# Attention and experts on one core: the second norm's moments moved up by one head, its scaling split three and one

### What is the reference?

```python
h = _layernorm(x, axis=-1) * (1 + ca) + sa
x = x + ga * _L0_attn_ref(h, ...)            # 8 x 512 x 256, 16 heads, causal
h = _layernorm(x, axis=-1) * (1 + cb) + sb   # the second norm
x = x + gb * _L0_ffn_ref(h, ...)             # 16 experts, 512 tokens each, and a shared expert
```

### What was edited?

VectorE's `moments2` is issued behind head 1 of the even unit instead of behind head 2. ScalarE scales blocks 0, 1 and 2 behind head 3 and block 3 behind head 4, instead of two and two. The semaphore `a_th` still counts once for each pair of blocks. In the last unit the four blocks are scaled together as they were.

```diff
-        def scale2(b, half):
+        def scale2(b, ks):
             e.wait_ge(g_rs2, b + 1)
             if b:
                 e.wait_ge(g_h2, 2 * b)
-            for k in (2 * half, 2 * half + 1):
+            for k in ks:
                 m = e.activation(th[:, k, :], X[:, b % 4, k, :], ACT.Identity, bias=nm2[:, k:k + 1], scale=rs2[:, k:k + 1])
-            m.then_inc(a_th, 1)
+                if k % 2:
+                    m.then_inc(a_th, 1)
...
-                    if k in (3, 4) and old2:
-                        scale2(b - 2, k - 3)
+                    if k == 3 and old2:
+                        scale2(b - 2, (0, 1, 2))
+                    if k == 4 and old2:
+                        scale2(b - 2, (3,))
...
                     if k == 6 and not new:
-                        scale2(NB - 2, 0)
-                        scale2(NB - 2, 1)
+                        scale2(NB - 2, range(4))
...
-                    if k == 2 and old2:
+                    if k == 1 and old2:
                         moments2(b - 2)
```

### What does the profiler show before the change?

One profiled execution on the slowest core, in us unless ns is written; L12 is line 12 of the kernel. 1 busy time (PEld: TensorE's weight loads), 2 busy tenths in 40 slices (PEclk: granted clock), 3 DMA queues, 4 the chain that ended last, 5 costly groups with the idle time before them and its releaser, 6 DMA issues.

```text
span 1137.7 us, 20773 instructions
## 1 busy us (share of the span) xinstructions
PE 1099.2 (97%) x6969; PEld 832.9 (73%) x6970; DVE 868.5 (76%) x2167; ACT 594.7 (52%) x1086; POOL 682.1 (60%) x776
## 2 busy tenths in 40 slices
PE   9899999999999998999899999999999999999996
PEld 4554655656656676888888888888888888888885
DVE  5687888888888597778887788877788777887662
ACT  2366777877877663222355444553445544445441
POOL 5244676686686564554967656565555665566544
PEclk9798999999999999999999999999999999999998
DMA  6544556767767544775355654556545564455621
GB/s 199 94 111 93 120 151 163 189 142 184 177 133 199 191 163 155 230 225 164 104 168 136 142 139 120 155 135 155 132 116 152 135 165 129 120 146 138 168 56 19
DMA packets 100329, 165.37 MB, mean 145 GB/s; under 512 B 18424, under 2 KB 65016, under 8 KB 98176
## 3 DMA queue, kind: packets, MB, share of 16 engines
q1 hardware_dynamic: 83600, 137.44, 43.2%
q0 software_dynamic: 14336, 25.70, 11.7%
q10 hardware_dynamic: 2288, 0.92, 0.5%
HBM read 103.71 MB, written 34.11 MB: 121 GB/s over the span
## 4 chain that ended last, share of the span: by engine, by line
PE 62%; POOL 9%; issue 9%; DVE 9%; ACT 4%; DMA 4%; ACTq 1%; SPq 0%; POOLq 0%; DVEq 0%
PE MB L587 14%; PE LB L587 13%; PE LB L679 4%; PE MB L972 4%; PE LB L972 4%; PE UB L587 4%; PE UB L717 4%; PE MB L973 2%; PE LB L973 2%; DVE junk L1384 2%; PE XB L587 2%; POOL out_y L2091 2%; POOL HTl L2014 1%; DVE HF L1736 1%; DVE OH L1709 1%
## 5 line engine op out<-in xcount | busy, mean ns | idle before, releaser
L2014 POOL TENSOR_TENSOR HTl<-HF,HTh 128x512 fp32r<-128x512 f32 x156 | 217.6, 1401 | 126.2 <-ACT HTh L1130 121.9
L1384 DVE CUSTOM_DVE_ANT_0 junk<-MB,MK 128x256 bf16<-128x256 f32 (+3 forms) x512 | 219.8, 486 | 52.7 <-PE MB L656 51.9
L1895 POOL TENSOR_SCALAR_AFFINE_SELECT P<-P 128x256 f32<-128x256 f32 x256 | 99.5, 412 | 122.1 <-ACT P L1069 121.9
L2091 POOL DMA_INDIRECT out_y<-EO,IDX x64 | 100.8, 1575 | 85.9 <-DVE EO L1849 72.4
L1141 ACT ACTIVATE SIL<-LB,gbT 128x512 f32<-128x512 f32 x64 | 43.9, 686 | 185.2 <-PE LB L587 185.1
L1067 ACT ACTIVATE P<-LB 128x768 f32<-128x768 f32 x128 | 103.7, 810 | 57.2 <-PE LB L679 57.1
L656 PE MATMUL MB<-KS,QS 48*128 48x256 f32 (+3 forms) x512 | 127.6, 359 | 5.2 <-DVE NM L1384 2.3
L1130 ACT ACTIVATE HTh<-HF 128x512 fp32r<-128x512 f32 x156 | 97.7, 627 | 65.9 <-DVE HF L1736 65.8
L679 PE MATMUL LB<-QS,KS 50*128 50x256 f32 (+3 forms) x512 | 123.6, 355 | 8.4 <-ACT P L1067 6.1
L679 PEld LDWEIGHTS LB<-QS,KS 50*128 50x128 f32 x512 | 77.8, 188 | 56.3 <-issue 29.7
L1736 DVE SCALAR_TENSOR_TENSOR HF<-MB,ubT,SIL 128x512 f32<-128x512 f32 x64 | 47.7, 745 | 63.8 <-PE MB L587 28.5
(11 more groups left out here) (327 smaller groups left out, 2948.1 us busy)
## 6 DMA issues: line engine op xcount, KB each, us to landing
WR<-in_gw SPq DMA_DIRECT2D x16, 1024.0 KB, 8.0
WR<-in_uw SPq DMA_DIRECT2D x16, 1024.0 KB, 5.0
WR<-in_dw SPq DMA_DIRECT2D x16, 1024.0 KB, 5.2
QS<-ST SPq DMA_DIRECT2D x96, 128.0 KB, 3.8
KS<-ST SPq DMA_DIRECT2D x93, 128.0 KB, 4.7
hD<-h SPq DMA_DIRECT2D x8, 1024.0 KB, 7.5
XT<-hD SPq DMA_DIRECT2D x7, 1024.0 KB, 8.1
X<-in_x SPq DMA_DIRECT2D x8, 512.0 KB, 4.5
```

What stands on the lines that cost most here:

```text
L1384: m = e.tensor_tensor_reduce(junk[:, o:o + w], MB[:, o:o + w], MK[:, 512 - w:512], 1.0, -3e38, ALU.add, ALU.max, NM[:, k // 4, 4 * (k % 4) ...
L2014: e.tensor_tensor(HTl[:, slot, :], hf_of(n)[:], HTh[:, slot, :].bitcast(F32), ALU.subtract).then_inc(g_ht, 1)
L2091: e.indirect_dma_start(out=out2, out_offset=bass.IndirectOffsetOnAxis(ap=IDX[x_ % 3][:, q:q + 1], axis=0), in_=EO[:, q, :], in_offset=None ...
```

### How fast was the old version?

| | before |
|---|---|
| time, median of 3 | 1140.28 us (1138.96 to 1144.3) |
| profiled execution, its own time | 1139.74 us |
| its span | 1137.7 us |
| mean granted TensorE clock | 0.981 of full speed |
| busy, whole span | TensorE 97%, VectorE 76%, GpSimd 60%, ScalarE 52% |
| busy from 242 to 286 us (44 us) | TensorE 42.69, VectorE 37.17, ScalarE 34.10, GpSimd 32.12 us |

### What was expected?

TensorE was taken to bound attention, except once per batch, when the chain of waits runs through VectorE, GpSimd and ScalarE. Gaining 0.4 to 0.5 us in six even units, 2.7 us off 1140.28, gave 1137.6 us, range 1134.0 to 1141.2.

### Did it help?

New time over old: 0.9976, so close to no change.

The changed kernel takes 1137.01 us (median of 20 runs, 1134.12 to 1142.42), against 1140.32 us (median of 20 runs, 1137.40 to 1144.30) for the kernel before in the same comparison. The ratio is 0.9976, with a 95% interval of 0.9966 to 0.9986, so the change is worth 1.6 to 3.9 us of the 1140.32, 2.7 us in the middle. The prediction was 1137.6 us.

The account below looks back on a forecast made before the run.

Parts of the forecast that it names:

- One scaling less brings head 5's exponential 0.54 us sooner, at most the 0.67 us of TensorE's wait: ScalarE behind head 4: one block left halves the scaling, so head 5's exponential starts about 0.54 us sooner, at most 0.67.
- GpSimd's 0.71 us of idle time pays for the third scaling, so head 4 starts about when it did: ScalarE behind head 3: moments a head sooner free GpSimd's 0.71 us, paying the extra 0.55 us; head 4's start stays.
- The 0.37 us of moments ahead of the maxima delay TensorE by up to 0.3 us, mostly hidden behind ScalarE: VectorE: 0.37 us of moments before head 2's maxima; up to 0.3 us delay, mostly hidden because ScalarE's scalings set exponential starts.
- 0.4 to 0.5 us in six even units, 2.7 us: Attention: 0.4 to 0.5 us gained per batch in six even units from the third batch on, 2.7 us or 0.24%.
- The prediction's 2.2 us in four places between 200 and 455 us: TensorE in attention: waits for exponentials held back by ScalarE's scalings, said to add up to 2.2 us.
- The slower outcome, three scalings that begin late while nothing comes back: Maxima delay carries through TensorE, late scalings hold head 5's exponential about 0.5 us: some 0.6 us six times, 1143.9 us.
- Nothing large from the stages after attention: Stages after attention keep their work, so nothing large was expected from them; no size given.

### Why was the prediction right?

**The main cause.** In the even unit of five batches TensorE waited 0.62 to 0.67 us for the exponential of head 5 (heads are counted from 0), because two scalings of the second norm (1.09 us) stood in front of it on ScalarE. The change takes one of the two away and puts it behind head 3, into idle time that opens there because VectorE's moments, and GpSimd's work on them, come sooner. TensorE's wait for exponentials between 132 and 355 us fell from 3.6 to 0.3 us, these five batches gained 0.47 to 0.65 us each at head 6, and the kernel went from 1140.32 to 1137.01 us, a ratio of 0.9976 [0.9966, 0.9986].

**Both halves are needed, except in the first such batch.** With only the moments moved, and the scaling two and two, the batches around 230, 280 and 320 us gained 0.13 to 0.17 us: ScalarE had the room behind head 3 and idled 0.50 us in it, while the pair of scalings still held head 5. With only the scaling split three and one they gained nothing (0.03 us at most): ScalarE still idled 0.91 us for GpSimd and then did three scalings, which pushed head 4 back by 0.48 us and so ate what head 5 got. With both, 0.47 to 0.50 us. The first batch, around 145 us, is another case: there the moments alone gave 0.67 us and both changes 0.65, where ScalarE did not idle for TensorE in front of head 4 and the split had no idle time to fill (a reading of that trace; no run tests it). Over all of attention from that batch on, the traces gain 2.28 us with both, 1.78 us with the moments alone and 0.10 us with the split alone; waits for transfers of maxima, at different places in each trace, are in these sums. The kernel times tell the halves from the whole less well: 1139.14 us (ratio 0.9992 [0.9976, 1.0008]) with the moments alone, 1139.65 us (0.9995 [0.9983, 1.0007]) with the split alone.

How far each start lies from where it was before, in the unit around 280 us, counted from head 2 of that unit (us; worked out from the timelines, negative is sooner):

| kernel | head 3 | head 4 | head 5 | head 6 |
|---|---|---|---|---|
| both changes | +0.26 | -0.17 | -0.61 | -0.49 |
| moments alone | +0.26 | -0.15 | -0.12 | -0.13 |
| split alone | 0.00 | +0.48 | 0.00 | -0.01 |
| both, moments computed twice | +0.53 | +0.10 | -0.35 | -0.22 |
| both, all four scalings behind head 3 | +0.26 | +0.24 | -0.62 | -0.49 |

**The sum, term by term.**

- *One scaling less brings head 5's exponential 0.54 us sooner, at most the 0.67 us of TensorE's wait.* Right in kind. It came 0.61 us sooner, of which 0.44 us arose between head 4 and head 5, and 0.49 us is left at head 6. The limit is real: the exponential now starts 0.04 us after the logits it reads. With all four scalings behind head 3 head 5 came no sooner (0.62 us), so the step has nothing more to give there.
- *GpSimd's 0.71 us of idle time pays for the third scaling, so head 4 starts about when it did.* Slightly too cautious: GpSimd's idle time is gone, three scalings took 1.59 us, and head 4 started 0.17 us sooner.
- *The 0.37 us of moments ahead of the maxima delay TensorE by up to 0.3 us, mostly hidden behind ScalarE.* The delay was sized well, 0.26 us at head 3. That it is hidden is the step that failed. In the unit around 280 us ScalarE and GpSimd are off the chain of waits after the change, and the chain runs through the moments into the maxima and on to TensorE. With the moments computed twice, 0.27 us more at head 3 came out as 0.27 us less gain at head 6, where the clock was full. That the first 0.26 us is paid as well is read from the chain; no run shows it by itself.
- *0.4 to 0.5 us in six even units, 2.7 us.* The trace has 0.47 to 0.65 us in five, 2.58 us. The sixth should not have been counted: in the trace before it has no such wait, and TensorE waits there for transfers of maxima, 0.32 and 0.63 us at two places and 0.98 us at one after the change. (The prediction's 2.2 us in four places between 200 and 455 us are three waits of 0.67 us behind a pair of scalings and one of 0.20 us at 383 us, which the change leaves as it was.) Over the whole of attention 2.28 us are gained from the first such batch on. So the early head 4, the price that was not hidden and a batch too many stand inside a sum that came out right; that it did so this closely is in part luck. The medians differ by 3.3 us, and the interval, 1.6 to 3.9 us, holds both.
- *The slower outcome, three scalings that begin late while nothing comes back.* The first half of it is the split alone, which lost 0.48 us at head 4 and got it back at head 5; it ended at no change, not slower.
- *Nothing large from the stages after attention.* In the two traces they took 733.7 us before and 733.9 us after.

**What stays open.** With all four scalings behind head 3 the batches at full clock matched those of the changed kernel, but the time was 1140.24 us with a wide interval, 0.9972 to 1.0009 of the kernel before. In its one trace a fall of the granted clock in the first of these batches cost 1.35 us; as the trace had come into it 1.10 us ahead, it was level with that of the changed kernel to 0.07 us by the end of attention. The 1.5 us that it was slower in the end arose nearly all behind attention, where nothing was changed: from the last head of attention to the end the six traces here, one of each kernel, take 733.7 to 735.7 us. How much of a difference between two medians comes from there is open too, also for the 1139.14 us of the kernel with only the moments moved.

### What carries over to other kernels?

When an engine does small work for another stage between its main pieces, find the piece that a third engine is waiting for, and move the small work to where its engine idles; but first see what ends that idle time, because in three like batches here the earlier input alone was worth 0.13 to 0.17 us and the move alone nothing, and the two together gave 0.47 to 0.50. Look at more than one batch: in the first one the earlier input alone gave all of it. The gain ends where the exponential meets the matmul that feeds it, and then the chain of waits lies elsewhere: what was hidden before the change (0.26 us of VectorE's time) has to be priced against the chain after it.

### What did the runs show of the hardware?

- The clock can fall behind small waits, and need not. With the moments computed twice TensorE's visible waits at head 2 to 3 of unit 6 were 0.19 and 0.25 us, each about as long as the one wait of 0.24 us in the changed kernel; from 193 us on the granted clock stood at half, 1.2 GHz, and that batch lost 3.14 us against the changed kernel in place of the 0.27 us that VectorE's work cost elsewhere. In units 8 and 10 of the same trace the waits were 0.22 and 0.25 us and 0.18 and 0.24 us, and the clock stayed full; what decides is not shown. The Trainium skill, in "TensorE: Matmul & The Clock Gate", section "A second HAM failure mode: psum-queue depth-cycling", tells of a kernel whose short idles between groups of matmuls made the clock swing between its two levels; unit 6 agrees, with those 0.19 and 0.25 us, and units 8 and 10 show no swing.
- The mean granted clock goes with the spread of equal runs: 20 runs of the changed kernel lie between 1134.12 us (clock 0.984) and 1142.42 us (0.977), a spread more than twice the change's 3.3 us. A single pair of runs would have said nothing here; the gain of the changed kernel, read from the starts of the same instruction batch by batch, repeated to 0.03 us in four of the six batches.
- A scaling of 128x256 on ScalarE takes 0.60 us alone, and two, three and four in a row take 1.09, 1.59 and 2.08 us: each further one costs 0.49 to 0.50 us.
